# Attention scores from two float32r parts in place of three bf16 parts

## Chip, cores and metric

The kernel runs on one core of a Trainium2 chip. The metric is the device time of one execution in microseconds (us), as the median of the runs.

## What is computed

Four sequences of 1024 tokens, 128 numbers wide, go through a state-space layer and three attention layers with a mixture of experts behind the first and the third. Only the attention scores matter here. Per layer, sequence and head (16 heads of 8 numbers) the reference computes

```
scores = jnp.einsum('bhqd,bhkd->bhqk', q, k) / jnp.sqrt(jnp.asarray(hd, x.dtype))
attn = jax.nn.softmax(scores, axis=-1)
o = jnp.einsum('bhqk,bhkd->bhqd', attn, v)
```

Layers 0 and 2 are as shown. Layer 1 is masked (a query sees only keys up to itself), and its heads have 32 further rotary numbers that all heads share, so that its dot products run over 40 numbers. Inputs are float32, and the scores are needed to nearly float32 accuracy.

## The kernel before

**Parts.** A float32 score is made of bf16 products: q and k are each cut into three bf16 parts (step `qk_parts`, L1487 to 1502: two subtractions and a cast on POOL per 128x512 block), and the parts are stored several times over in DRAM (`q_parts`, `k_parts`; `rq_parts`, `rk_parts` for the rotary numbers) so that the six part products that matter lie along the contraction rows. In layers 0 and 2 a head takes 6 x 8 = 48 rows, and three more rows carry the negative row maximum of the query (its three parts, against rows of ones), 51 in all. Two heads lie in the two halves of the 128 rows of the tile RK (rows 0 to 50 and 64 to 114). In layer 1 a head takes two products of up to 128 rows each.

**Two passes over the scores.** A first product (`maximum`, L870, rows without the maximum) gives a 128x1024 tile of scores per block of 128 queries in two matmuls of 512 columns; DVE takes its row maximum, negated (L1294). A whole head is 8 such units. POOL cuts the 128x8 maxima into three bf16 parts (`max_cut`, L1517 to 1523), PE turns them (L976), ACT copies them out (L1126), and SP sends them by DMA into the rows of RK that are kept for them (`send`, L1681). The second product (`main`, L848 in layers 0 and 2; L845 and L846, two accumulating products, in layer 1) gives the transposed scores less the maximum, 128 keys x 512 queries at a time; ACT takes the exponential (L1135) into PB, and PE multiplies by V in float32 (`av`, L989): four main tiles per group, into the four 32-column groups of the array at once. In layer 1, tiles on the diagonal get a mask added by a bf16 matmul of 128 columns (L873 and L850).

**Order.** All engines follow one list of steps that a planner writes beforehand (`order_of_work`) with a table of costs in us per step (`COST`). The loop is a `score` step: two main tiles of 512 queries and, 26 steps ahead of where the main tiles will need it, one unit of the maximum (four units in three steps in layer 1). On PE the main tiles and the two matmuls of the unit alternate; the main tiles share three PSUM banks, the units have two tiles of two banks. In between the planner puts `av`, `send`, `spread` (results to W) and "side" steps: projections, norms, the experts, and q, k and v of the next layer, all of them in float32 on PE. Each engine works its steps strictly in this order, so PE stands still when the next product on its list waits for ACT or DVE.

**Slots.** RK holds the operands of several heads: 16 slots in layers 0 and 2, 6 in layer 1. `fetch` (L1615 to 1638, on SP) fills a slot by DMA once the main tiles of its last user are done: two DMAs in layers 0 and 2 (one of q, one of k), four to eight in layer 1. In layer 1 POOL also clears three rows with a memset (L1475) each time a slot is used again, waiting for the same main tile.

Of the kernel before, what the change touches and what calls it, by code (L numbers as in the profile page):

```python
# [7 lines left out]
F32 = mybir.dt.float32  # L8
BF16 = mybir.dt.bfloat16
I32 = mybir.dt.int32  # L10
ACT = mybir.ActivationFunctionType
ALU = mybir.AluOpType
# [22 lines left out]
class Gate:  # L35
# [15 lines left out]
    "qk_parts": (("POOL", 3.1), ("SP", 3.8), ("DMA", 2.0)), "rope": (("PE", 0.95),), "rope_mul": (("DVE", 0.7),),  # L51
    "rope_out": (("DVE", 0.7), ("ACT", 0.7)), "rope_parts": (("POOL", 3.1), ("SP", 6.0), ("DMA", 2.0)),
    "v": (("PE", 1.1),), "v_out": (("ACT", 1.2),), "max_cut": (("POOL", 1.0),),
    "send": (("PE", 0.25), ("ACT", 0.3), ("SP", 0.7), ("DMA", 2.2)), "os": (("ACT", 0.6),),
# [9 lines left out]
    "store": (("DVE", 0.7), ("SP", 0.7)), "fetch": (("SP", 1.4), ("DMA", 3.0)),  # L64
# [66 lines left out]
class Layer:  # L131


    def __init__(self, number):
        self.number, self.causal = number, number == 1
        if self.causal:
            self.mains = [(kt, hh, qh, max(0, 128 * kt - 512 * qh)) for kt in range(8) for hh in range(2)
                          for qh in range(kt // 4, 2)]
            self.q_seq, self.k_seq = ((0, 2), (1, 3), (4,)), ((2, 3), (1, 4), (0,))
            self.slots, self.scale = 6, 1.0 / float(np.sqrt(40.0))  # L140
        else:
            self.mains = [(kt, hh, qh, 0) for kt in range(8) for hh in (1, 0) for qh in range(2)]
            self.q_seq, self.k_seq = ((0, 3, 5), (1, 4), (2,)), ((0, 1, 2), (3, 4), (5,))
            self.slots, self.scale = 16, 1.0 / float(np.sqrt(8.0))
        self.n2 = len(self.mains)
        self.tiles = self.n2 * PAIRS

    def slot(self, u):

        return u % 6 if self.causal else (u + 4 * self.number) % 16  # L150
# [5 lines left out]
def user_before(L, u):  # L156

    ly = LAYERS[L]
    if u >= ly.slots:
        return L, u - ly.slots  # L160
    s = ly.slot(u)
    if L == 0 or (L == 1 and s < 2):
        return None
    if L == 1:
        return 0, max(v for v in range(UNITS) if LAYERS[0].slot(v) // 4 + 2 == s)
    return 1, max(v for v in range(UNITS) if LAYERS[1].slot(v) == 2 + s // 4)


def order_of_work():
# [58 lines left out]
    def qkv(L, b, t=0.0):  # L228

        ly = LAYERS[L]  # L230
        nq, nk = (sum(len(m) for m in x) for x in (ly.q_seq, ly.k_seq))
        yield from take("qkv")
        cleared = [t, t]
        for c in (2 * b, 2 * b + 1):
            for which in range(2):
# [5 lines left out]
                cleared[s] = parts("qk", L, b, c, which, 128, (nq, nk)[which], s, t1)  # L241
                yield t
            if ly.causal:
# [9 lines left out]
                cleared[s] = parts("rope", L, b, c, 2, 64, nq + nk, s, t1)  # L253
# [204 lines left out]
    def fetch():  # L458
# [8 lines left out]
        n = (2 if not ly.causal else 8 if u % H < ly.slots else 4) + (u < ly.slots)  # L467
        P.do("fetch", L, u, before=before, total=P.count(("slot", ly.slot(u)), 16 * n),
             zero=P.count("zero", 1) if ly.causal and u >= ly.slots else 0)
# [21 lines left out]
    def send():  # L491
        t, L, u = to_send.pop(0)
        sent[L, u] = P.do("send", L, u, banks=(P.misc(),), total=P.count(("sent", u % 4), 16), after=t)
# [25 lines left out]
    def score(h):  # L519
# [12 lines left out]
        for i in range(2):  # L532
            for t, (k, _) in mains[i:i + 1]:
                ly = LAYERS[L]
                kt, hh, qh, c0 = ly.mains[t % ly.n2]
                if kt == 0:
                    pe = max(pe, sent[L, 2 * (t // ly.n2) + hh])
                pe = max(pe, P.free[k]) + (0.22 if not ly.causal else 0.3 + (512 - c0) / 2400)
# [3 lines left out]
            for (Lu, u, qt), (k, _) in us:  # L542
                n = 128 * (qt + 1) if LAYERS[Lu].causal else 1024
                pe = max(pe, P.free[k]) if i == 0 else pe
                pe += n / 4800 if LAYERS[Lu].causal else 0.02 if mains else 0.22
# [74 lines left out]
M0, E0 = 96, 104  # L620


def build(nc, ins, out):
    P = order_of_work()
    steps, step_of = P.steps, P.step_of
    with ExitStack() as ctx:
# [3 lines left out]
        def sem(name):  # L630
# [10 lines left out]
        RK = sb("RK", [128, 12288])  # L641
        SC = sb("SC", [128, 2, 1280])
# [17 lines left out]
        nms = sb("nms", [24, 4, 128], BF16)  # L660
# [10 lines left out]
        rk = sb("rk", [128, 24])  # L671
        bank = [ctx.enter_context(nc.psum_tensor(f"bank{i}", [128, 512], F32))[:, :] for i in range(4)]
# [3 lines left out]
        KD = nc.dram_tensor("k_parts", (B, 6, 128, 1024), BF16, kind="Internal").ap()  # L676
        RQD = nc.dram_tensor("rq_parts", (B, 5, 32, 1024), BF16, kind="Internal").ap()
# [4 lines left out]
        RKD = nc.dram_tensor("rk_parts", (B, 5, 32, 1024), BF16, kind="Internal").ap()  # L682
# [5 lines left out]
                                          "w_l2", "gb", "idx", "rope", "tri", "rk")}  # L688
# [17 lines left out]
        nm_parts, zeroed, av_done = sem("nm_parts"), sem("zeroed"), sem("av_done")  # L706
# [7 lines left out]
        ZS, WS = RK[:, 0:4096], RK[:, 5632:9728].rearrange("p (t d) -> p t d", d=128)  # L714
        w_in, a_rep, b_rep, c_rep, wo_t = (RK[:, 4096 + 256 * i:4352 + 256 * i].rearrange("p (c n) -> p c n", c=2) for i in range(5))
        gsb, h4, bb = RK[:, 5376:5440], RK[:, 5440:5568], cols[:, 36:40]
# [20 lines left out]
        def slot(L, u, k, r0=0, r1=128):  # L737

            s, r = LAYERS[L].slot(u), 0
            o = 2048 * s + 512 * k  # L740
            if not LAYERS[L].causal:
                o, r = 4096 + 1024 * (s // 2) + 512 * k, 64 * (s % 2)
            return RK[r + r0:r + r1, o:o + 512].bitcast(BF16)

# [1046 lines left out]
```

## Time and profile before

| | |
|---|---|
| median of 3 runs | 2960.04 us (2950.39 to 2978.99) |
| profiled execution, its own time | 2960.04 us |
| its span in the trace | 2958.2 us |
| busy over the span: PE, DVE, ACT, POOL | 2478.0, 1859.9, 1752.5, 946.3 us |
| chain that ended last, largest shares | PE 31%, DVE 8%, ACT 5% |

The profiled execution is the median run, and 1.8 us of its time lie outside the span. PE is the tensor engine's products, PEld its weight loads, which lie beside the products. Durations of a single product contain the time to its result, so the work of a product in a stream is read from the distance between starts. A float32 product stands as two records in the trace, a bf16 product as one. The first main tile starts at 168.1 us, layer 1's at 1057.6 us, layer 2's at 1919.3 us, and the last main tile at 2811.1 us; what follows is the last sequence's experts and the store.

### The profile page before, as it was taken

What the parts mean: (1) busy time and instruction counts of PE and PEld (TensorE: products, weight loads), DVE (VectorE), ACT (ScalarE), POOL (GpSimd) and SP (SyncE); (2) the same over time, 40 slices, a digit from 0 to 9 for tenths busy, and PEclk for the clock granted to TensorE, in tenths of its full rate; (3) what the DMA queues carried; (4) which work ended last, traced back from release to release, by engine and by line L of the source; (5) the groups of instructions that cost most, each with busy time, mean ns of one, the idle gap of its engine ahead of it and who ended that gap; (6) DMA issues with size and microseconds to landing.
All of it is one profiled execution on the core that took longest, in us unless ns stands there. A gap on an engine that the chain in (4) does not pass through costs nothing.

```text
span 2958.2 us, 43878 instructions
## 1 busy us (share of the span) xinstructions
PE 2478.0 (84%) x15830; PEld 921.4 (31%) x15830; DVE 1859.9 (63%) x2684; ACT 1752.5 (59%) x3591; POOL 946.3 (32%) x1581
## 2 busy tenths in 40 slices
PE   2499988888988999889989999978989889989834
PEld 1222222222312344344434434312224224223224
DVE  6578986786787555445445545677975775786210
ACT  1058866766766655444545545468867767777611
POOL 4152022263254236437415124023031132223132
PEclk9579988998999999999999999989989989999757
DMA  2332012212322321340331122112113114203113
GB/s 68 126 107 63 27 29 67 75 45 68 91 66 65 96 58 39 105 132 26 96 93 62 55 60 64 31 44 63 36 40 120 44 32 124 61 13 101 60 45 120
DMA packets 152281, 200.83 MB, mean 68 GB/s; under 512 B 25201, under 2 KB 104945, under 8 KB 151889
## 3 DMA queue, kind: packets, MB, share of 16 engines
q1 hardware_dynamic: 133664, 137.14, 15.4%
q0 software_dynamic: 17536, 59.58, 6.6%
q8 instruction: 127, 2.08, 0.3%
q10 hardware_dynamic: 864, 1.30, 0.1%
q14 instruction: 90, 0.73, 0.1%
HBM read 136.47 MB, written 57.93 MB: 66 GB/s over the span
## 4 chain that ended last, share of the span: by engine, by line
PE 31%; DVE 8%; ACT 5%; DMA 3%; SPq 3%; issue 2%; POOL 1%; another core or an unknown queue 1%; ACTq 0%; POOLq 0%; DVEq 0%
PE bank L989 11%; DVE small L1294 6%; PE unit L870 5%; PE bank L848 4%; ACT PB L1135 3%; PE bank L845 2%; PE bank L846 2%; PE bank L1042 2%; PE bank L1052 2%; SPq L1629 1%; DMA RK<-rk_parts 1%; DMA WX<-in_experts,WI 1%; PE bank L943 1%; SPq L1632 1%; PE bank L1001 1%
## 5 line engine op out<-in xcount | busy, mean ns | idle before, releaser
L1294 DVE TENSOR_REDUCE small<-unit 128x1 f32<-128x1024 f32 (+7 forms) x1536 | 1589.1, 1064 | 700.4 <-PE unit L873 352.2
L1135 ACT ACTIVATE PB<-bank 128x512 f32<-128x512 f32 (+2 forms) x2816 | 1435.9, 573 | 742.6 <-PE bank L848 330.4
L870 PE MATMUL unit<-RK 48*128 48x512 bf16 (+4 forms) x2816 | 908.8, 385 | 159.6 <-DVE small L1294 101.7
L989 PE MATMUL bank<-PB,VP 128*32 128x512 f32 (+3 forms) x5632 | 819.4, 616 | 15.8 <-ACT PB L1135 8.5
L848 PE MATMUL bank<-RK 51*128 51x512 bf16 x2048 | 705.1, 404 | 94.0 <-ACT PB L1135 53.4
L870 PEld LDWEIGHTS unit<-RK 48*128 48x128 bf16 (+1 forms) x2816 | 213.3, 96 | 617.1 <-DVE small L1294 281.1
L848 PEld LDWEIGHTS bank<-RK 51*128 51x128 bf16 x2048 | 156.3, 95 | 561.8 <-ACT PB L1135 310.0
L1517 POOL CAST small<-small 128x8 bf16<-128x8 f32 x192 | 37.3, 194 | 838.5 <-DVE small L1294 741.2
L845 PE MATMUL bank<-RK 128*128 128x512 bf16 (+3 forms) x768 | 251.4, 330 | 8.0 <-ACT PB L1135 3.4
L846 PE MATMUL bank<-RK 128*128 128x512 bf16 (+3 forms) x768 | 251.4, 329 | 0.0
L1553 POOL DMA_INDIRECT WX<-in_experts,WI x120 | 114.9, 958 | 362.7 <-DVE XSB L1416 175.2
L989 PEld LDWEIGHTS bank<-PB,VP 128*32 128x32 f32 x5632 | 129.7, 111 | 248.3 <-issue 178.2
L1042 PE MATMUL bank<-XT,WX 128*128 128x128 f32 x720 | 112.2, 306 | 22.4 <-DMA WX<-in_experts,WI 20.2
L1042 PEld LDWEIGHTS bank<-XT,WX 128*128 128x128 f32 x720 | 97.4, 210 | 61.4 <-issue 38.3
L1052 PE MATMUL bank<-WX,HT 128*128 128x128 f32 x720 | 111.7, 295 | 2.0
L850 PE MATMUL bank<-maskb,identb 128*128 128x128 bf16 x512 | 112.7, 220 | 0.0
L1052 PEld LDWEIGHTS bank<-WX,HT 128*128 128x128 f32 x720 | 92.7, 198 | 57.0 <-ACT HT L1171 19.7
L1416 DVE COPY XSB<-bank 128x128 f32<-128x128 f32 x60 | 17.4, 289 | 146.6 <-PE bank L1052 146.4
L873 PE MATMUL unit<-maskb,identb 128*128 128x128 bf16 x512 | 108.8, 220 | 0.0
L1495 POOL TENSOR_TENSOR SC<-SC 128x512 f32<-128x512 f32 (+1 forms) x52 | 60.2, 1158 | 132.3 <-ACT SC L1106 94.7
L845 PEld LDWEIGHTS bank<-RK 128*128 128x128 bf16 x768 | 75.3, 98 | 85.7 <-issue 36.2
L1475 POOL MEMSET RK<- 3x1024 bf16 x58 | 54.9, 947 | 143.0 <-PE bank L850 138.2
(171 smaller groups left out, 1959.3 us busy)
## 6 DMA issues: line engine op xcount, KB each, us to landing
q_parts<-SC SPq DMA_DIRECT2D x136, 128.0 KB, 1.8
k_parts<-SC SPq DMA_DIRECT2D x136, 128.0 KB, 1.8
RK<-q_parts SPq DMA_DIRECT2D x128, 96.0 KB
RK<-k_parts SPq DMA_DIRECT2D x128, 96.0 KB
RK<-rq_parts SPq DMA_DIRECT2D x48, 192.0 KB
RK<-rk_parts SPq DMA_DIRECT2D x48, 192.0 KB
XSB<-x_sorted SPq DMA_DIRECT2D x40, 192.0 KB
y_sorted<-XSB SPq DMA_DIRECT2D x40, 192.0 KB, 3.9
```

What stands on the lines that cost most here:

```text
L845: e.matmul(bank[k][:, c0:512], slot(L, u, 1)[:, ks], slot(L, u, 0)[:, qs], start=True, stop=False)
L846: p = e.matmul(bank[k][:, c0:512], slot(L, u, 3)[:, ks], slot(L, u, 2)[:, qs], start=False, stop=not diag)
L848: p = e.matmul(bank[k][:, :], slot(L, u, 1, 0, 51)[:, ks], slot(L, u, 0, 0, 51)[:, qs], start=True, stop=True)
L850: p = e.matmul(bank[k][:, c0:c0 + 128], identb[:, :], maskb[:, 128:256], start=False, stop=True)
L870: p = e.matmul(unit[k // 2 - 2][:, c0:c1], slot(L, u, 0, 0, rows)[:, 128 * qt:128 * qt + 128], slot(L, u, 1, 0, rows)[:, c0:c1], start=Tru ...
L873: p = e.matmul(unit[k // 2 - 2][:, c1 - 128:c1], identb[:, :], maskb[:, 0:128], start=False, stop=True)
L989: p = e.matmul(bank[k][32 * j:32 * j + 32, c0:512], VP[:, 8 * (pr // 8) + kt, 9 * h:9 * h + 32], prob(L, t)[:, c0:512], start=(kt == 0), s ...
L1042: p = e.matmul(bank[k][:, 128 * f:128 * f + 128], expert(w)[0][:, 128 * f:128 * f + 128], sorted_t(M, b, j), start=True, stop=True)
L1052: p = e.matmul(bank[k][:, 0:128], HT[:, s.n % HTN, 128 * f:128 * f + 128], expert(w)[1][:, 128 * f:128 * f + 128], start=(f == 0), stop=(f ...
L1135: e.activation(prob(L, t)[:, c0:512], bank[k][:, c0:512], ACT.Exp, scale=LAYERS[L].scale).then_inc(bank_free[k], 1)
L1294: e.tensor_reduce(small[:, u % 4, qt:qt + 1], unit[k // 2 - 2][:, 0:128 * (qt + 1) if LAYERS[L].causal else 1024], AX.X, ALU.max, negate=T ...
L1553: e.indirect_dma_start(WX[:, k, 0:(642, 1024)[M]], None, ins["experts%d" % M], bass.IndirectOffsetOnAxis(WI[:, j:j + 1], 0)).then_inc(wloa ...
```

## The change

q and k are cut into two float32r parts each (the value rounded to that type, and the rest), which needs one subtraction in place of three operations. Three copies of each are stored, for the three part products high x high, high x low and low x high: 24 rows for 8 numbers, 120 rows for 40. With two rows for the two parts of the maximum a head takes 26 rows in layers 0 and 2 and 122 in layer 1. Layer 1's main tile is then one product instead of two. In layers 0 and 2 a head's keys are split into two halves of 512, each with its own copy of q, and lie in two of four 32-row quarters: a head takes two quarters, two heads all four. The main tiles are reordered so that the two tiles of a step use different key halves, and the two matmuls of a unit also use one half each. All of RK becomes float32r; the slots take more columns. A fetch has four DMAs in place of two in layers 0 and 2 (q twice, k's halves), two or four in place of four or eight in layer 1; a send has two DMAs in place of one in layers 0 and 2. The memset on POOL is gone. The transposed maxima (L976) are float32 in place of bf16. The planner's costs are adapted.

```diff
-    "store": (("DVE", 0.7), ("SP", 0.7)), "fetch": (("SP", 1.4), ("DMA", 3.0)),
+    "store": (("DVE", 0.7), ("SP", 0.7)), "fetch": (("SP", 2.4), ("DMA", 3.0)),
...
-            self.mains = [(kt, hh, qh, 0) for kt in range(8) for hh in (1, 0) for qh in range(2)]
+            self.mains = [(kt + 4 * (qh ^ r), hh, qh, 0, kt + r == 0, kt == 3 and r == 1) for kt in range(4) for r in range(2)
+                          for hh in (1, 0) for qh in range(2)]
...
-                pe = max(pe, P.free[k]) + (0.22 if not ly.causal else 0.3 + (512 - c0) / 2400)
+                pe = max(pe, P.free[k]) + (0.12 if not ly.causal else 0.08 + (512 - c0) / 2400)
...
-        RK = sb("RK", [128, 12288])
+        RK = sb("RK", [128, 12288], F32R)
-        QD = nc.dram_tensor("q_parts", (B, 6, 128, 1024), BF16, kind="Internal").ap()
+        QD = nc.dram_tensor("q_parts", (B, 3, 128, 1024), F32, kind="Internal").ap()
...
+        def q_of(L, u, g, r0, r1):
+
+            ly = LAYERS[L]
+            r, o = 0 if ly.causal else 64 * (ly.slot(u) % 2) + 32 * g, ly.place(u)[0]
+            return RK[r + r0:r + r1, o:o + 1024]
...
-                if ly.causal:
-                    e.matmul(bank[k][:, c0:512], slot(L, u, 1)[:, ks], slot(L, u, 0)[:, qs], start=True, stop=False)
-                    p = e.matmul(bank[k][:, c0:512], slot(L, u, 3)[:, ks], slot(L, u, 2)[:, qs], start=False, stop=not diag)
-                else:
-                    p = e.matmul(bank[k][:, :], slot(L, u, 1, 0, 51)[:, ks], slot(L, u, 0, 0, 51)[:, qs], start=True, stop=True)
+                half, rows, k0 = (0, M0 + 2, 128 * kt) if ly.causal else (kt // 4, 26, 128 * (kt % 4))
+                p = e.matmul(bank[k][:, c0:512], k_of(L, u, half, 0, rows)[:, k0:k0 + 128], q_of(L, u, half, 0, rows)[:, q0:q1],
+                             start=True, stop=not diag)
...
-                p = e.matmul(unit[k // 2 - 2][:, c0:c1], slot(L, u, 0, 0, rows)[:, 128 * qt:128 * qt + 128],
-                             slot(L, u, 1, 0, rows)[:, c0:c1], start=True, stop=not diag)
+                half, rows, k0 = (0, M0, c0) if ly.causal else (i, 24, 0)
+                p = e.matmul(unit[k // 2 - 2][:, c0:c1], q_of(L, u, half, 0, rows)[:, 128 * qt:128 * qt + 128],
+                             k_of(L, u, half, 0, rows)[:, k0:k0 + c1 - c0], start=True, stop=not diag)
...
-                    e.transpose(bank[k][0:24, 0:64].bitcast(BF16), pts[:, 0:24], identb[:, :]).then_inc(bank_full[k], 1)
+                    e.transpose(bank[k][0:16, 0:128], small[:, u % 4, 8:24], identf[:, :]).then_inc(bank_full[k], 1)
...
-                        e.memset(slot(L, u, 0, M0, M0 + 3), 0.0).then_inc(zeroed, 1)
...
-                    tick(e.tensor_tensor(x, x, sp[:, 0:512], ALU.subtract))
-                    behind()
-                    tick(e.tensor_copy(sp[:, 512:1024], x))
-                    behind()
-                    e.tensor_tensor(low, x, sp[:, 512:1024], ALU.subtract).then_inc(done, 1)
+                    e.tensor_tensor(x.bitcast(F32R), x, hi, ALU.subtract).then_inc(done, 1)
...
-                        e.dma_start(slot(L, u, 0, 0, 48), QD[b, :, rows, :]).then_inc(slot_sem[t], 16)
-                        e.dma_start(slot(L, u, 1, 0, 48), KD[b, :, rows, :]).then_inc(slot_sem[t], 16)
+                        for k in range(2):
+                            e.dma_start(q_of(L, u, k, 0, 24).bitcast(F32), QD[b, :, rows, :]).then_inc(slot_sem[t], 16)
+                            e.dma_start(k_of(L, u, k, 0, 24).bitcast(F32), KD[b, :, rows, 512 * k:512 * k + 512]).then_inc(slot_sem[t], 16)
```

In layer 0 the order on PE stays: main tiles (L848, now L856) and units (L870, now L879) alternate, two of each per step, then a group of `av` (L989, now L998). Two steps and a group, before:

```order
L848 MATMUL bank0<-RK 128x512
L870 MATMUL unit1<-RK 128x512
L848 MATMUL bank2<-RK 128x512
L870 MATMUL unit1<-RK 128x512
L870 MATMUL unit0<-RK 128x512
L848 MATMUL bank1<-RK 128x512
L870 MATMUL unit0<-RK 128x512
L848 MATMUL bank0<-RK 128x512
L989 MATMUL bank3<-PB,VP 32x512 x4
```

And the same place now:

```order
L856 MATMUL bank0<-RK 128x512
L879 MATMUL unit1<-RK 128x512
L856 MATMUL bank1<-RK 128x512
L879 MATMUL unit1<-RK 128x512
L879 MATMUL unit0<-RK 128x512
L856 MATMUL bank2<-RK 128x512
L879 MATMUL unit0<-RK 128x512
L856 MATMUL bank0<-RK 128x512
L998 MATMUL bank3<-PB,VP 32x512 x4
```

The first four rows are one step. Before, its four products lay in two row halves, two in each; now each of the four has a row quarter of its own.

At the start of layer 1, PE has two rows per main tile before (L845, L846), with a mask product behind the diagonal ones (L850) and behind units (L873):

```order
L870 MATMUL unit0<-RK 128x512
L845 MATMUL bank1<-RK 128x512
L846 MATMUL bank1<-RK 128x512
L850 MATMUL bank1<-maskb,identb 128x128
L870 MATMUL unit0<-RK 128x256
L873 MATMUL unit0<-maskb,identb 128x128
L845 MATMUL bank0<-RK 128x512
L846 MATMUL bank0<-RK 128x512
L845 MATMUL bank2<-RK 128x384
L846 MATMUL bank2<-RK 128x384
L850 MATMUL bank2<-maskb,identb 128x128
```

And now (L856 main tile, L859 and L882 masks):

```order
L879 MATMUL unit0<-RK 128x512
L856 MATMUL bank1<-RK 128x512
L859 MATMUL bank1<-maskb,identb 128x128
L879 MATMUL unit0<-RK 128x256
L882 MATMUL unit0<-maskb,identb 128x128
L856 MATMUL bank0<-RK 128x512
L856 MATMUL bank2<-RK 128x384
L859 MATMUL bank2<-maskb,identb 128x128
```

One product of each main tile is gone; of the 1024 mask products, 859 now stand right in front of a float32r product.

On SP, a pair of heads of layer 0 has two fetches, a `spread` (W and sums) and two sends (nms), before:

```order
L1636 DMA RK<-q_parts 48x1x1024
L1637 DMA RK<-k_parts 48x1x1024
L1636 DMA RK<-q_parts 48x1x1024
L1637 DMA RK<-k_parts 48x1x1024
L1661 DMA W<-OS 8x512 x4
L1662 DMA sums<-OS 4x512
L1681 DMA RK<-nms 3x8x128 x2
```

And now:

```order
L1631 DMA RK<-q_parts 24x1x1024
L1632 DMA RK<-k_parts 24x1x512
L1631 DMA RK<-q_parts 24x1x1024
L1632 DMA RK<-k_parts 24x1x512
L1631 DMA RK<-q_parts 24x1x1024
L1632 DMA RK<-k_parts 24x1x512
L1631 DMA RK<-q_parts 24x1x1024
L1632 DMA RK<-k_parts 24x1x512
L1655 DMA W<-OS 8x512 x4
L1656 DMA sums<-OS 4x512
L1676 DMA RK<-nms 2x8x128 x4
```

11 DMAs per pair became 17, in the same order of steps.

## Rows read from the trace of the kernel before

**Rows 1.** Busy us by stretch: start:end length, PE PEld DVE ACT POOL, PE clock, DMA share, GB/s

```profile
190.00:1060.00 870.00, 760.19 (x4782) 223.98 (x4774) 654.19 (x830) 615.09 (x1277) 293.04 (x491) 0.94 0.22 65
1060.00:1925.00 865.00, 785.62 (x5350) 353.13 (x5346) 451.73 (x782) 443.68 (x1005) 332.40 (x551) 0.98 0.23 69
1925.00:2805.00 880.00, 777.04 (x5010) 249.32 (x5010) 614.60 (x686) 638.47 (x1216) 208.56 (x414) 0.92 0.20 62
2805.00:2958.00 153.00, 62.94 (x344) 51.27 (x336) 14.55 (x56) 19.93 (x33) 42.69 (x44) 0.61 0.25 80
300.00:400.00 100.00, 91.29 (x624) 21.71 (x618) 89.86 (x83) 80.47 (x162) 10.92 (x42) 0.98 0.10 28
```

**Rows 2.** What PE waited for in layer 0 (two rows) and layer 1 (one row)

```profile
PE unit L870 <- DVE small L1294: 33.5, 57, 2.6
PE bank L848 <- ACT PB L1135: 24.9, 48, 2.8
...
PE unit L870 <- DMA RK<-rk_parts: 22.5, 8, 3.6
```

**Rows 3.** Timeline of PE in layer 0: start us, duration us, instruction, shapes, count

```profile
341.27 0.39 PE L848 MATMUL bank<-RK 51*128 51x512 bf16 x1
341.27 0.39 PE L870 MATMUL unit<-RK 48*128 48x512 bf16 x1
341.50 0.38 PE L848 MATMUL bank<-RK 51*128 51x512 bf16 x1
341.50 0.59 PE L870 MATMUL unit<-RK 48*128 48x512 bf16 x2
341.72 0.38 PE L848 MATMUL bank<-RK 51*128 51x512 bf16 x1
...
342.72 1.06 PE L989 MATMUL bank<-PB,VP 128*32 128x512 f32 x8
```

**Rows 4.** Timeline of PE in layer 1, two places

```profile
1061.65 0.38 PE L846 MATMUL bank<-RK 128*128 128x512 bf16 x1
1061.86 0.33 PE L845 MATMUL bank<-RK 128*128 128x384 bf16 x1
1062.02 0.33 PE L846 MATMUL bank<-RK 128*128 128x384 bf16 x1
...
1071.60 0.22 PE L846 MATMUL bank<-RK 128*128 128x128 bf16 x1
1071.65 0.22 PE L850 MATMUL bank<-maskb,identb 128*128 128x128 bf16 x1
1071.71 0.27 PE L870 MATMUL unit<-RK 128*128 128x256 bf16 x1
1071.82 0.22 PE L873 MATMUL unit<-maskb,identb 128*128 128x128 bf16 x1
```

**Rows 5.** Groups of the whole span: the second product of layer 1's main tiles

```profile
L846 PE MATMUL bank<-RK 128*128 128x512 bf16 (+3 forms) x768 | 251.4, 329 | 0.0
```

**Rows 6.** Timeline of PE: float32 and bf16 products with few columns, float32 products

```profile
437.20 1.96 PE L1011 MATMUL bank<-WT,ZT 128*128 128x12 f32 x16
...
453.67 0.40 PE L1023 MATMUL bank<-OHB,trib 128*128 128x56 bf16 x7
...
643.62 0.66 PE L890 MATMUL bank<-identf,Z 128*128 128x128 f32 x4
...
646.68 1.12 PE L943 MATMUL bank<-ZT,WT 128*128 128x512 f32 x2
```

**Rows 7.** Groups of layer 0: maxima on DVE, exponentials on ACT (count, busy us, mean ns)

```profile
L1294 DVE TENSOR_REDUCE small<-unit 128x1 f32<-128x1024 f32 (+2 forms) x503 | 582.3, 1190 | 170.0 <-PE unit L870 121.0 <-remote 22.0 <-PE unit L873 20.2
L1135 ACT ACTIVATE PB<-bank 128x512 f32<-128x512 f32 x1006 | 529.0, 604 | 186.7 <-PE bank L848 159.8 <-remote 19.6 <-issue 5.2
```

**Rows 8.** POOL's memset (groups), and issue times on SP (duration ns min/median/max)

```profile
L1475 POOL MEMSET RK<- 3x1024 bf16 x58 | 54.9, 947 | 143.0 <-PE bank L850 138.2
...
L1636 SPq DMA_DIRECT2D RK<-q_parts x128: 688/720/871, 124.4 to 2579.0; - x128
L1681 SPq DMA_DIRECT2D RK<-nms x192: 726/761/829, 157.9 to 2769.7; - x192
```

More of the change, by code:

```diff
@@ L8 @@
 F32 = mybir.dt.float32
+F32R = mybir.dt.float32r
 BF16 = mybir.dt.bfloat16
@@ L50 @@
     "turned": (("PE", 1.1), ("ACT", 0.7)), "qk": (("PE", 0.95),), "qk_out": (("ACT", 1.35),),
[L51 to L54, printed above, removed]
+    "qk_parts": (("POOL", 1.3), ("SP", 2.0), ("DMA", 2.0)), "rope": (("PE", 0.95),), "rope_mul": (("DVE", 0.7),),
+    "rope_out": (("DVE", 0.7), ("ACT", 0.7)), "rope_parts": (("POOL", 1.3), ("SP", 3.8), ("DMA", 2.0)),
+    "v": (("PE", 1.1),), "v_out": (("ACT", 1.2),), "max_cut": (("POOL", 0.5),),
+    "send": (("PE", 0.25), ("ACT", 0.3), ("SP", 1.3), ("DMA", 2.2)), "os": (("ACT", 0.6),),
     "spread": (("SP", 3.2), ("DMA", 2.2)), "rate_in": (("SP", 0.7), ("DMA", 2.5)), "rate": (("DVE", 1.0),),
@@ L160, in user_before @@
         return L, u - ly.slots
[L161 to L166, printed above, removed]
+    a, b = ly.place(u)
+    shared = [v for v in range(UNITS) if L and LAYERS[L - 1].place(v)[0] < b and LAYERS[L - 1].place(v)[1] > a]
+    return (L - 1, max(shared)) if shared else None
 def order_of_work():
@@ L240, in qkv @@
                 yield t1
-                cleared[s] = parts("qk", L, b, c, which, 128, (nq, nk)[which], s, t1)
+                cleared[s] = parts("qk", L, b, c, which, 128, 3, s, t1)
                 yield t
@@ L466, in fetch @@
             before = main_bank[before[0], lb.n2 * (before[1] // 2 + 1) - 1]
-        n = (2 if not ly.causal else 8 if u % H < ly.slots else 4) + (u < ly.slots)
-        P.do("fetch", L, u, before=before, total=P.count(("slot", ly.slot(u)), 16 * n),
-             zero=P.count("zero", 1) if ly.causal and u >= ly.slots else 0)
+        n = 2 + 2 * (u % H < ly.slots) + (u < ly.slots) if ly.causal else 4 + 2 * (u < ly.slots)
+        P.do("fetch", L, u, before=before, total=P.count(("slot", ly.slot(u)), 16 * n))
         to_fetch.pop(0)
@@ L492, in send @@
         t, L, u = to_send.pop(0)
-        sent[L, u] = P.do("send", L, u, banks=(P.misc(),), total=P.count(("sent", u % 4), 16), after=t)
+        sent[L, u] = P.do("send", L, u, banks=(P.misc(),), before=P.total.get(("sent", u % 4), 0), total=P.count(("sent", u % 4), 16 if LAYERS[L].causal else 32), after=t)
     def spread():
@@ L1123, in scalar @@
                     (k, n), = s.banks
-                    g.wait_ge(sent_sem[u % 4], s.more["total"] - 16)
+                    g.wait_ge(sent_sem[u % 4], s.more["before"])
                     g.wait_ge(bank_full[k], n)
-                    e.activation(nms[:, u % 4, :], bank[k][0:24, 0:64].bitcast(BF16), ACT.Copy).then_inc(bank_free[k], 1)
+                    e.activation(nms[:, u % 4, :], bank[k][0:16, 0:128], ACT.Copy).then_inc(bank_free[k], 1)
                 elif kind == "score":
@@ L1469, in gpsimd @@
                         tail = (ssm_x, b + 1)
-                elif kind == "fetch":
-                    L, u = a
-                    if s.more["zero"]:
-                        filled(g, [s.more["before"]])
-                        g.wait_ge(*tail)
-                        e.memset(slot(L, u, 0, M0, M0 + 3), 0.0).then_inc(zeroed, 1)
-                        tail = (zeroed, s.more["zero"])
                 elif kind == "ln_out" and not at_start(a[0], a[1]):
@@ L1488, in gpsimd @@
                     L, b, c, which = a
-                    x, sp, low = scratch(s.more["slot"], s.more["rows"])
+                    x, hi = scratch(s.more["slot"], s.more["rows"])
                     g.wait_ge(*tail)
@@ L1679, in sync @@
                     taken(g, s.banks)
[L1680 to L1681 removed]
+                    for k in range(1 if LAYERS[L].causal else 2):
+                        r = M0 if LAYERS[L].causal else 24
+                        e.dma_start(q_of(L, u, k, r, r + 2).bitcast(F32).rearrange("p (t c) -> p t c", t=8),
+                                    nms[:, u % 4, :].bitcast(F32)).then_inc(sent_sem[u % 4], 16)
                 elif kind == "store":
```

145 lines of the change are left out of this document (66 added, 79 removed).

## The prediction

> **What bounds the kernel now.** I read the busy times by stretch first, then what PE waited for, then PE's timeline at two places, then the groups. The stretches [rows 1] cut the span into layers 0, 1 and 2 (870, 865 and 880 us) and a tail of 153 us without main tiles. In all three layers PE is the fullest engine: 760, 786 and 777 us busy, 87%, 91% and 88%. But the distance to the next engine differs. In layer 1 DVE (452) and ACT (444) are half empty, so PE alone sets the time. In layers 0 and 2 DVE has 654 and 615 us of work and ACT 615 and 638, some 70 to 75%: PE leads by only 15%, and the waits [rows 2] show that PE there already stands still for DVE's maxima (33.5 us) and ACT's exponentials (24.9 us). So a microsecond taken from PE is worth about one in layer 1, and less than one in layers 0 and 2. How full the engines can be together is seen from 300 to 400 us, a stretch with little side work [rows 1]: PE 91%, DVE 90%, ACT 80%.
>
> The timeline [rows 3] shows a cycle of layer 0. At 341.27 a main tile and a matmul of a unit start together, one in each row half; the next two follow at 341.50, the next at 341.72. So a pair in the two halves takes 0.22 us, as one product of 512 columns does in layer 1 [rows 4], and a step of four products takes two pairs, 0.45 us. The `av` group, four float32 products in four column groups (8 records), takes 1.06 us, no more than one float32 product of 512 columns alone, 1.12 us [rows 6]: four groups of the array do run at once there.
>
> **Part 1: four row quarters in layers 0 and 2.** The four products of a step lie in four quarters. If they run as the pairs do, a step takes one distance, 0.22 us, instead of two: 0.225 us less in each of 512 steps (1024 main tiles, two a step), 115 us of PE per layer. No row shows four row groups at once, nor a float32r product. The bounds for its streaming are the bf16 row, 0.22 us for 512 columns, and the float32 row, (1.12 - 0.17)/0.22 = 4.3 times that (0.17 is the time to the result, 0.39 less 0.22). I take the bf16 row: a float32 product stands as two records because it carries the full value, while float32r keeps so much less that the kernel must store the rest as a second part; two parts do what three of bf16 did.
>
> PE's work falls to 760 - 115 = 645 us in layer 0 and 662 in layer 2, so there the three engines stand level: 645, 654, 615 and 662, 615, 638. The cover of the saving is then DVE, whose 1190 ns per unit [rows 7] do not change. With nobody clearly ahead in an order that is fixed, I take the fullest engine at 85%, between today's 87% and what more coupling would cost: 654/0.85 = 769 us for layer 0 and, with 4 us from part 3, 666/0.85 = 784 for layer 2. That is -101 and -96 us.
>
> The Trainium skill ("TensorE: Matmul & The Clock Gate", section "Measured speedup vs the span model") gives four row tiles of 512 columns a measured gain of 3.07 instead of 4. By that a step would take 0.22 x 4 / 3.07 = 0.29 us, an estimate, which leaves 0.16 us a step, 82 us of PE per layer, and a total some 50 us above mine. No row here shows four row tiles, so I keep the distance of the pair.
>
> **Part 2: one product instead of two in layer 1.** 768 products go [rows 5]. Their distances are 0.21 to 0.22, 0.16, 0.11 and 0.05 us for 512, 384, 256 and 128 columns [rows 4]; by the code 384 have 512 columns and 128 each of the others: 84 + 41 = 125 us. Against this stand the weight loads. A bf16 load is hidden even behind a mask product: 1071.65 to 1071.71 with the next load inside [rows 4]. The float32 load shows where products are short: 16 records in 1.96 us, less 0.26 for the last, is 0.113 us each, where seven bf16 records take 0.40 in all [rows 6]. A float32r weight is as wide in memory as a float32 one. Behind products of 256 columns and more such a load stays hidden; behind a mask product of 0.053 us it sticks out by 0.06 us. 859 of the mask products stand right before a float32r product: 0 us if float32r loads like bf16, 52 us if like float32. I take the second, the nearer row. PE's work becomes 786 - 125 + 52 + 4 = 717 us; DVE and ACT stay far below, so at today's 91% the layer takes 788 us: -77.
>
> The Trainium skill (the same page, section "Weight-path perf modes — Fast Weight Load (FWL) and DoubleRow") says that the fast weight load is only used for types other than FP32, and it does not name float32r. The trace agrees for bf16 and float32 (0.05 against 0.113 us). If float32r counts as FP32, the rule gives my 52 us; if not, the total is lower by about 57.
>
> **Part 3: the rest.** The 192 transposes of the maxima become float32: four float32 transposes take 0.66 us [rows 6], about 0.12 each, against 0.05 in bf16: 4 us per layer, counted above. POOL loses two of three operations per cut, half of each `max_cut` and 58 memsets of 947 ns that also held its queue [rows 8]. POOL is 24 to 38% busy [rows 1] and hardly waited for, so I cost this at nothing; the gain could be 10 us in layer 1. On SP a pair of heads gets four more fetch DMAs of 0.72 us and two more sends of 0.76 us [rows 8], 4.4 us more in the 27 us that a pair of layer 0 takes (16 steps of 870/512 us). That is hidden as long as the maxima arrive in time: a head's last unit runs 26 - 15 = 11 steps, some 16 us, before its first main tile. Fetches carry 288 instead of 192 KB in layers 0 and 2, and the same bytes in layer 1; with DMA at 0.20 to 0.23 [rows 1] I cost it at nothing, and leave the 22.5 us that layer 1 waits for rotary rows [rows 2]. The head of the kernel and the tail do not touch scores: nothing.
>
> **Sum.** The profiled execution took 2960.0 us (span 2958.2), and it is the median run. -101 - 77 - 96 = -274, so 2686; I say 2685. Its own range: at best PE's full 115 us come back twice, divided by the clock of 0.94 and 0.92 [rows 1], and loads are free (-134 in layer 1): -380, 2580. At worst of the plain case the levelled engines reach 80% and layer 1 returns 60: about 2800.
>
> **Rivals.**
> *Loads in series.* If the four loads of a step go one after the other at the float32 price, 4 x 0.113 = 0.45 us, the step takes as long as before, and only layer 1 gains: 2960 - 77 + 8 = 2891. For it: only bf16 loads, at half the price, are seen beside products of the other half. Against it: the first products in both halves start at the same 341.27 [rows 3], so their loads did not queue by 0.05 us.
> *Slow float32r products (slower than before).* Place: every score product. With r times the bf16 time, layers 0 and 2 change by 512 x (0.22r - 0.45) each, layer 1 by 125(r - 2) for the main tiles and 125(r - 1) for the units, whose columns are as many. Together 475r - 836: above about r = 1.7 the kernel loses. At r = 2 it is +114 us, some 3075; at the float32 row's 4.3 it is over 4100 us. For it: every 4-byte product in the trace runs at 4.3. Against it: the two parts, as said.
> *Maxima arrive late.* If 11 steps shrink with the faster steps to some 13 us and a send stands behind eight fetches (5.8 us) and a spread (5 DMAs), a main tile waits 2 us at each of 64 pairs: 130 us given back, 2815. Against it: PE waits for no send today.
> *The clock.* It was granted at 0.94 with PE 87% busy and at 0.61 in the tail with 41% [rows 1]; it is at one of two levels, 1.2 or 2.4 GHz, at each moment. PE would be busy 84% of the shorter layers, so I expect no drop; at 0.90 PE's 650 us grow by 28 per layer, which lies inside the plain range.
>
> **Numbers.** Plain case 0.62; loads in series 0.17; slow products 0.10; late maxima 0.07; better than 2600 0.04. A measurement of this kernel tells about 1% (30 us) from no change. All but the slow products are faster: 0.90, less 0.04 for series loads that also lose part of layer 1: faster 0.86, same 0.04, slower 0.10. The range takes in the series case and leaves out the slow one and the best corner: 2600 to 2900.
>
> **What would show it.** Right: in layers 0 and 2 four score products start within 0.02 us and the next four 0.22 us later; layer 1 has one product per main tile at the same distances, with 0.11 us from a mask product to the product behind it; the layers take about 770, 790 and 785 us; DVE is the fullest engine in layer 0. Wrong: products 0.11 us apart in a step (series loads), distances above 0.22 us for 512 columns (slow products), PE waiting for DMA into RK from nms (late maxima), or unchanged layers 0 and 2 with four products at once, which would mean that DVE and ACT, not PE, set the time all along.

## The result, and the profile after

The changed kernel takes 3435.7 us (median of 12 runs, 3415.1 to 3470.4) against 2957.9 us of the kernel before (12 runs, 2950.4 to 2979.0): a ratio of 1.161, 95% interval 1.157 to 1.164. It is slower by 16%, where I had forecast 2685 us. The profiled execution has a span of 3442.0 us, 483.8 more than before.

First, where the time is. The stretches run from the first main tile of layer 0 to the first masked main tile of layer 1, from there to its last one, and on to the last main tile of layer 2. Columns as in [rows 1]. Before:

```profile
168.10:1058.10 890.00, 778.41 (x4874) 230.45 (x4874) 667.29 (x848) 628.65 (x1304) 303.41 (x508) 0.94 0.22 67
1058.10:1919.10 861.00, 782.86 (x5328) 352.28 (x5327) 446.84 (x777) 440.48 (x998) 332.40 (x551) 0.98 0.23 69
1919.10:2811.10 892.00, 787.21 (x5060) 251.28 (x5059) 620.49 (x691) 645.79 (x1231) 208.56 (x414) 0.92 0.20 61
```

After, the same three and the stretch that answers to the last of [rows 1]:

```profile
188.50:1276.30 1087.80, 992.66 (x4862) 344.22 (x4863) 670.69 (x844) 632.19 (x1301) 245.60 (x341) 0.71 0.19 60
1276.30:2183.10 906.80, 805.66 (x4557) 419.51 (x4556) 441.48 (x776) 427.81 (x998) 206.42 (x309) 0.91 0.22 67
2183.10:3299.30 1116.20, 1021.24 (x5060) 373.19 (x5060) 627.73 (x691) 650.90 (x1231) 177.67 (x282) 0.67 0.17 54
...
300.00:400.00 100.00, 93.76 (x395) 25.23 (x398) 57.53 (x50) 53.99 (x107) 2.37 (x12) 0.50 0.07 22
```

Layer 0 lost 198 us, layer 2 224, layer 1 46; the first main tile comes 20 us later, and the tail is 4 us shorter: 484 in all. DVE and ACT have the work they had (671 and 632 us in layer 0, against 667 and 629). What differs beside PE is the clock: 0.71 and 0.67 where 0.94 and 0.92 had been granted. From 300 to 400 us it is 0.50 from end to end, the lower of its two levels (1.2 GHz), though PE's records fill 94% of that stretch; before, 91% went with 0.98 [rows 1]. The clock line of the page, 40 slices of the span, shows the same, low in the two layers with row quarters and high in layer 1. After, and then before:

```profile
PEclk9565557967867789998999898576558557766756
```

```profile
PEclk9579988998999999999999999989989989999757
```

What that costs is seen best in products that the change does not touch. The `av` products (L998 after, L989 before; columns: length, PE and PEld busy with counts, clock, DMA share, GB/s) are the same 2040 records in each of layers 0 and 2. After:

```profile
188.50:1276.30 1087.80, 402.50 (x2040) 46.82 (x2040) 0.71 0.19 60
...
2183.10:3299.30 1116.20, 429.79 (x2040) 48.40 (x2040) 0.67 0.17 54
```

Before:

```profile
168.10:1058.10 890.00, 290.35 (x2040) 41.83 (x2040) 0.94 0.22 67
...
1919.10:2811.10 892.00, 301.50 (x2040) 42.26 (x2040) 0.92 0.20 61
```

They take 112 and 128 us more: 240 of the 422 us that these layers lost, in unchanged work.

PE is busy with the score products of the two layers for 933 us, 161 more than the 771 before. In a stretch at the higher clock from end to end it needs 0.186 us for one (36.37 us for 196), and needed 0.175 before (columns: length, PE and PEld busy with counts, the other engines, clock, DMA share, GB/s; a second stretch of each gives 0.181 and 0.178). After, then before:

```profile
608.70:697.40 88.70, 36.37 (x196) 14.89 (x196) 0.00 (x0) 0.00 (x0) 1.00 0.31 89
```

```profile
208.40:382.50 174.10, 90.44 (x516) 22.51 (x516) 0.00 (x0) 0.00 (x0) 0.00 (x0) 1.00 0.16 51
```

For the 4030 score records of the two layers this difference makes some 15 to 40 us, an estimate from these stretches. The rest of the 161 us is put down to the clock, the only other thing that changed for them.

PE's timeline after, in the stretch at 0.50 and at a place with the higher clock, answers to [rows 3]:

```profile
341.45 1.93 PE L998 MATMUL bank<-PB,VP 128*32 128x512 f32 x8
343.32 0.79 PE L856 MATMUL bank<-RK 26*128 26x512 f32 x1
...
343.92 0.62 PE L856 MATMUL bank<-RK 26*128 26x512 f32 x1
...
612.01 0.49 PE L879 MATMUL unit<-RK 24*128 24x512 f32 x1
612.01 0.49 PE L856 MATMUL bank<-RK 26*128 26x512 f32 x1
612.01 0.50 PE L879 MATMUL unit<-RK 24*128 24x512 f32 x1
612.02 0.50 PE L856 MATMUL bank<-RK 26*128 26x512 f32 x1
612.35 0.39 PE L879 MATMUL unit<-RK 24*128 24x512 f32 x1
```

The four quarters do start together (612.01). But the next product starts 0.34 us later at the higher clock (612.01 to 612.35) and 0.60 at the lower one (343.32 to 343.92), not 0.22. These are places where nothing but PE itself holds the next product; where it also waits for a bank to come free, it takes up to 0.50. The first four stand behind an `av` group or another whole-array product nearly everywhere, so the distance without such a product in front is not seen. An `av` group takes 1.93 us at the lower clock instead of 1.06. From 300 to 400 us DVE, which I had expected to be the fullest, waits for PE:

```profile
DVE small L1300 <- PE unit L879: 44.2, 28, 2.5
```

Layer 1, which answers to [rows 4]:

```profile
1601.36 0.23 PE L859 MATMUL bank<-maskb,identb 128*128 128x128 bf16 x1
1601.40 0.48 PE L879 MATMUL unit<-RK 120*128 120x512 f32 x1
1601.72 0.40 PE L856 MATMUL bank<-RK 122*128 122x512 f32 x1
1601.95 0.39 PE L879 MATMUL unit<-RK 120*128 120x512 f32 x1
```

A float32r product of 512 columns right behind a mask takes 0.32 us to the next start (1601.40 to 1601.72), where the bf16 products of [rows 4] took 0.22. One that stands behind 512 columns takes 0.23 (1601.72 to 1601.95): there the load is hidden. The loads themselves (PEld, at the higher clock) take 0.18 us in float32r; the bf16 products of [rows 3] had theirs in 0.09. After, then before:

```profile
612.01 0.18 PEld L856 LDWEIGHTS bank<-RK 26*128 26x128 f32 x1
```

```profile
341.27 0.09 PEld L870 LDWEIGHTS unit<-RK 48*128 48x128 bf16 x1
```

The late head of the kernel is one wait, in the first steps, for the spread of the maxima behind the first fetches (total us, times, longest us):

```profile
PE bank L856 <- DMA RK<-nms: 24.1, 1, 24.1
```

### The profile page after: what moved, and what is told of

Same layout as the page of the kernel before. It is cut to its first block, busy times and chain, and to the rows that moved or that the text cites. A ratio compares the mean times of both kernels' runs of the same rounds, so it can differ in the third digit from the quotient of the medians.

```text
span 3442.0 us, 41845 instructions
## 1 busy us (share of the span) xinstructions
PE 2941.9 (85%) x15062; PEld 1227.0 (36%) x15062; DVE 1861.1 (54%) x2676; ACT 1750.4 (51%) x3591; POOL 731.4 (21%) x1036
## 4 chain that ended last, share of the span: by engine, by line
PE 42%; ACT 5%; DMA 5%; DVE 3%; SPq 2%; issue 2%; POOL 1%; another core or an unknown queue 1%; ACTq 0%; POOLq 0%; DVEq 0%
PE bank L998 16%; PE bank L856 11%; PE unit L879 6%; ACT PB L1144 4%; DMA RK<-rk_parts 3%; DVE small L1300 2%; PE bank L1051 2%; PE bank L1061 1%; PE bank L859 1%; PE unit L882 1%; PE bank L952 1%; DMA WX<-in_experts,WI 1%; PE bank L985 1%; ACT L1144 1%
## 5 line engine op out<-in xcount | busy, mean ns | idle before, releaser
L856 PE MATMUL bank<-RK 26*128 26x512 f32 (+3 forms) x2816 | 1192.6, 580 | 182.4 <-ACT PB L1144 122.6
L879 PE MATMUL unit<-RK 24*128 24x512 f32 (+4 forms) x2816 | 1049.2, 576 | 108.3 <-DVE small L1300 53.2
L998 PE MATMUL bank<-PB,VP 128*32 128x512 f32 (+3 forms) x5632 | 1072.6, 803 | 22.0 <-ACT PB L1144 17.7
L856 PEld LDWEIGHTS bank<-RK 26*128 26x128 f32 (+1 forms) x2816 | 513.4, 233 | 859.3 <-issue 423.9
L879 PEld LDWEIGHTS unit<-RK 24*128 24x128 f32 (+1 forms) x2816 | 449.0, 234 | 500.4 <-issue 291.3
L1512 POOL CAST small<-small 128x8 fp32r<-128x8 f32 x192 | 37.9, 198 | 1361.7 <-DVE small L1300 1358.7
L998 PEld LDWEIGHTS bank<-PB,VP 128*32 128x32 f32 x5632 | 141.4, 124 | 272.5 <-issue 194.1
L859 PE MATMUL bank<-maskb,identb 128*128 128x128 bf16 x512 | 122.9, 240 | 0.0
L882 PE MATMUL unit<-maskb,identb 128*128 128x128 bf16 x512 | 120.3, 238 | 0.0
L1153 ACT ACTIVATE OS<-bank 128x512 f32<-128x512 f32 x96 | 57.3, 597 | 113.2 <-PE bank L998 113.0
L1496 POOL TENSOR_TENSOR SC<-SC 128x512 fp32r<-128x512 f32 (+1 forms) x52 | 66.2, 1273 | 229.1 <-ACT SC L1115 197.1
L1135 ACT ACTIVATE nms<-bank 16x128 fp32r<-16x128 f32 x192 | 47.8, 260 | 113.3 <-PE bank L985 113.1
L859 PEld LDWEIGHTS bank<-maskb,identb 128*128 128x128 bf16 x512 | 52.0, 101 | 60.0 <-issue 40.7
```

Of the source, the lines that this page charges most:

```text
L856: p = e.matmul(bank[k][:, c0:512], k_of(L, u, half, 0, rows)[:, k0:k0 + 128], q_of(L, u, half, 0, rows)[:, q0:q1], start=True, stop=not diag)
L859: p = e.matmul(bank[k][:, c0:c0 + 128], identb[:, :], maskb[:, 128:256], start=False, stop=True)
L879: p = e.matmul(unit[k // 2 - 2][:, c0:c1], q_of(L, u, half, 0, rows)[:, 128 * qt:128 * qt + 128], k_of(L, u, half, 0, rows)[:, k0:k0 + c1 ...
L882: p = e.matmul(unit[k // 2 - 2][:, c1 - 128:c1], identb[:, :], maskb[:, 0:128], start=False, stop=True)
L998: p = e.matmul(bank[k][32 * j:32 * j + 32, c0:512], VP[:, 8 * (pr // 8) + kt, 9 * h:9 * h + 32], prob(L, t)[:, c0:512], start=first, stop= ...
L1153: e.activation(OS[:, pr % 2, :], bank[k][:, :], ACT.Copy).then_inc(bank_free[k], 1)
```

## The experiments

Two theories: the clock (with four products at once PE finishes its scores too early, streams too little, and is granted 1.2 GHz), and the float32r products themselves (a load that is not hidden: 0.45 us per step whatever the layout, 0.10 us more in layer 1). The 0.45 us of the second theory were read at 639.65 to 640.10 us, where the next product also waits for a bank that DVE (L1420) frees. The layer times in this table are from each run's profile, in the order layer 0, 1, 2, with the granted clock. Only the ratios carry an interval; each is to the kernel before on the same chip.

| kernel | ratio to before | layer 0 | layer 1 | layer 2 |
|---|---|---|---|---|
| before | 1 | 890 at 0.94 | 861 at 0.98 | 892 at 0.92 |
| changed | 1.161 (1.157 to 1.164) | 1088 at 0.71 | 907 at 0.91 | 1116 at 0.67 |
| e1, halves | 1.090 (1.081 to 1.099) | 994 at 0.85 | 914 at 0.90 | 999 at 0.83 |
| e2, filler | 1.132 (1.126 to 1.138) | 1045 at 0.89 | 924 at 0.90 | 1054 at 0.86 |
| e3, two bf16 parts | 1.020 (1.007 to 1.033) | 992 at 0.76 | 776 at 0.94 | 944 at 0.81 |
| e4, before with bf16 `av` | 0.958 (0.952 to 0.965) | 873 at 0.67 | 810 at 0.93 | 851 at 0.66 |
| e5, bf16 parts in halves | 0.974 (0.969 to 0.978) | 897 at 0.92 | 770 at 0.96 | 903 at 0.90 |
| e6, masks last | 1.170 (1.163 to 1.177) | 1076 at 0.73 | 927 at 0.92 | 1119 at 0.67 |
| e7, e3 with filler | 1.018 (1.014 to 1.021) | 956 at 0.93 | 792 at 0.93 | 951 at 0.91 |

**e1: two halves instead of four quarters in layers 0 and 2**, still float32r, the halves padded with zero rows, 12 slots.

```
-                half, rows, k0 = (0, M0 + 2, 128 * kt) if ly.causal else (kt // 4, 26, 128 * (kt % 4))
+                half, rows, k0 = (0, M0 + 2 if ly.causal else 42, 128 * kt)
-            self.slots, self.scale = 16, 1.0 / float(np.sqrt(8.0))
+            self.slots, self.scale = 12, 1.0 / float(np.sqrt(8.0))
```

> The changed kernel with layers 0 and 2 laid out in two row halves again (42 rows per head, the 16 extra rows zero; 12 slots), still float32r, layer 1 as changed. Theory A (the clock: with four products at once PE has too little to stream and is granted 1.2 GHz): clock in layers 0 and 2 back above 0.9, these layers near 870 to 900 us, total 2900 to 3000 us. Theory B (float32r products themselves: the load of the next weights is not hidden outside the full array, 0.45 us from product to product): the distance stays 0.45 us in a half, a step takes 0.9 us, layers 0 and 2 above 1000 us, total above 3200 us.

```profile
380.97 0.50 PE L879 MATMUL unit<-RK 40*128 40x512 f32 x1
380.97 0.50 PE L856 MATMUL bank<-RK 42*128 42x512 f32 x1
381.31 0.40 PE L879 MATMUL unit<-RK 40*128 40x512 f32 x1
...
381.54 0.39 PE L879 MATMUL unit<-RK 40*128 40x512 f32 x1
...
383.69 0.64 PE L998 MATMUL bank<-PB,VP 128*32 128x512 f32 x4
```

3234 us, some 200 less than the changed kernel: a layout that streams twice as long for the same scores is faster. The second pair comes 0.34 us behind the first, against 0.22 in bf16 [rows 3], so the load shows in halves too. But the third pair comes only 0.23 us behind the second (381.31 to 381.54): the load shows once, behind an `av` group or a wait, and is hidden behind a pair. Both theories get a share, and neither forecast holds whole: the clock is at 0.85 and 0.83, not above 0.9, and a step does not take 0.9 us.

**e2: the changed kernel with useless work added**, one bf16 product of 128 rows and 512 columns per unit in layers 0 and 2, overwritten by the next product.

```
+                if not ly.causal and i == 0:
+                    g.wait_ge(pool_init, 1)
+                    e.matmul(unit[k // 2 - 2][:, 0:512], identb[:, :], FILL, start=True, stop=True)
```

> The changed kernel with one more product per unit in layers 0 and 2: a bf16 product of 128 rows and 512 columns of constants into the unit's bank, which the real product then overwrites; 1024 more products. Theory A: more to stream brings the clock in layers 0 and 2 from 0.71 and 0.67 to above 0.85 and the kernel gets faster by doing more: below 3300 us. Theory B: PE is the fullest engine and gets 1024 x 0.22 us more: 3550 to 3700 us.

The stretches of layer 0, and of 300 to 400 us:

```profile
187.60:1232.40 1044.80, 968.38 (x5257) 354.72 (x5347) 668.95 (x844) 655.80 (x1301) 245.18 (x341) 0.89 0.20 63
...
300.00:400.00 100.00, 96.56 (x598) 31.06 (x609) 78.55 (x67) 78.72 (x148) 3.66 (x19) 1.00 0.09 29
```

3359 us, not the forecast 3300 or less; but 512 more products per layer, and the kernel is faster by 77 us. The clock from 300 to 400 us goes from 0.50 to 1.00, and DVE gets through 79 us of work in that stretch instead of 58. Beside the added products only the clock differs there.

**e3: the two parts in bf16**, in the quarters as they are; the third part that bf16 needs is left out.

```
-        RK = sb("RK", [128, 12288], F32R)
+        RK = sb("RK", [128, 24576], BF16)
...
-                    e.tensor_tensor(x.bitcast(F32R), x, hi, ALU.subtract).then_inc(done, 1)
+                    e.tensor_tensor(low, x, hi, ALU.subtract).then_inc(done, 1)
```

> The changed kernel, same rows, quarters and order, with both parts in bf16 instead of float32r (the third bf16 part is left out, so scores keep some 16 bits). Theory A: the clock stays low in layers 0 and 2 (0.5 to 0.75), these layers 1000 to 1100 us; only layer 1 gains, 100 us: total 3200 to 3400 us. Theory B: products in a quarter 0.22 us apart, clock back, layers 0 and 2 near 780 us: total 2600 to 2750 us.

```profile
437.09 0.39 PE L856 MATMUL bank<-RK 26*128 26x512 bf16 x1
437.09 0.39 PE L879 MATMUL unit<-RK 24*128 24x512 bf16 x1
437.10 0.38 PE L856 MATMUL bank<-RK 26*128 26x512 bf16 x1
437.10 0.59 PE L879 MATMUL unit<-RK 24*128 24x512 bf16 x2
437.32 0.38 PE L856 MATMUL bank<-RK 26*128 26x512 bf16 x1
...
649.90 0.60 PE L879 MATMUL unit<-RK 24*128 24x512 bf16 x1
...
650.30 0.63 PE L879 MATMUL unit<-RK 24*128 24x512 bf16 x1
```

And the score products in a stretch at the higher clock:

```profile
356.90:483.20 126.30, 56.36 (x380) 14.89 (x380) 0.00 (x0) 0.00 (x0) 1.00 0.09 25
```

3027 us, between the two forecasts. At the higher clock bf16 quarters follow each other at 0.23 us (437.09 to 437.32), float32r ones at 0.34; at the lower one at 0.40 and 0.60. So 0.11 and 0.20 us of the latter are load. PE needs 0.148 us per score product at the higher clock, less than the 0.175 of the kernel before. Layer 1 takes 776 us, 131 less than with float32r. But layers 0 and 2, at 0.76 and 0.81, are still slower than before: without any float32r the layout in quarters brings the clock down.

**e4: the kernel before with weights and V in bf16 in its `av` products**, each then one record instead of two. Nothing of the change is in it; the `av` sums are those of bf16 operands.

```
-        VP = sb("VP", [128, NT, 168])
+        VP = sb("VP", [128, NT, 168], BF16)
-            return PB[:, t % NPB, :]
+            return PB[:, t % NPB, 0:256].bitcast(BF16)
```

> The kernel before with the weights and V in bf16 for the av products (scores untouched; the products with V keep bf16 accuracy), so that PE streams 0.22 instead of 0.85 us per group. Theory A: taking PE work away lowers the clock in layers 0 and 2 of this kernel as well, below 0.8, and gives back at least half of the 400 us saved: 2750 to 3000 us. Theory B (no float32r here): clock stays above 0.9, total 2550 to 2700 us.

```profile
169.10:1042.10 873.00, 775.59 (x3850) 244.18 (x3853) 669.48 (x848) 633.00 (x1304) 301.81 (x508) 0.67 0.22 68
...
300.00:400.00 100.00, 95.45 (x457) 21.12 (x457) 88.36 (x76) 80.19 (x161) 10.31 (x42) 0.50 0.11 31
```

The same drop in the kernel before: with half of each `av` group's records gone, 300 to 400 us is at 0.50, layer 0 at 0.67. The layer's PE busy time is 776 us, where 778 stood with twice the `av` records: what was taken out came back as slower products. (2844 us is still 4% below before.)

**e5: e3's two bf16 parts in e1's two halves**; the third part is left out as there.

> The changed kernel with its two parts in bf16 (the third part of a bf16 split is left out) and layers 0 and 2 in two row halves of 42 rows a head, two products of 512 columns side by side, the other rows zero. Clock theory (the quarters finish a step's scores too early and the engine streams too little): halves stream twice as long per unit as quarters, so the granted clock of layers 0 and 2 goes back to about 0.90 to 0.95 (0.76 and 0.81 with the same two parts in quarters), layers 0 and 2 take 880 to 900 us each (992 and 944 there), layer 1 keeps its 776, in all about 2870 us, below before. Theory of the float32r products themselves: with bf16 there is no load to pay for in either form, so halves only add streaming: layers 0 and 2 at or above 992 and 944 us, in all 3030 us or more.

```profile
165.10:1062.00 896.90, 792.43 (x4866) 227.68 (x4865) 669.15 (x846) 626.20 (x1302) 239.86 (x337) 0.92 0.17 49
1062.00:1831.90 769.90, 674.62 (x4558) 290.00 (x4556) 441.23 (x776) 413.36 (x998) 207.40 (x314) 0.96 0.17 49
```

2890 us, forecast 2870. Against e3, layers 0 and 2 stream their scores in twice the time and take 137 us less together, at 0.92 and 0.90. (Like e1 it also has twelve slots and the main tiles in the order of before; e7 keeps those of e3.) It is 2.6% below the kernel before; all of that comes from layer 1, which has one bf16 product where there were two.

**e6: the changed kernel with the mask products of a step behind all its score products**, so that at most one float32r load a step stands behind a mask product.

```
-                    p = e.matmul(bank[k][:, c0:c0 + 128], identb[:, :], maskb[:, 128:256], start=False, stop=True)
+                    masks.append((k, bank[k][:, c0:c0 + 128], 128))
...
+                    for k, o, m in masks:
+                        e.matmul(o, identb[:, :], maskb[:, m:m + 128], start=False, stop=True).then_inc(bank_full[k], 1)
```

> The changed kernel with the mask products of a step all behind its score products, so that one float32r load a step instead of one a mask stands behind a bf16 product. Theory that the float32r load shows where it follows a mask product (0.10 us more than before at each of 859 masks of layer 1): layer 1 goes from 907 us to about 840 to 850, layers 0 and 2 stay at about 1090 and 1116, in all about 3370 us. Clock theory alone: layer 1 (clock 0.91) was slow through the clock and not through the loads, so it stays within 10 us of 907, in all within 1% of the changed kernel.

```profile
1665.80 0.50 PE L858 MATMUL bank<-RK 122*128 122x512 f32 x1
1666.14 0.40 PE L882 MATMUL unit<-RK 120*128 120x512 f32 x1
1666.37 0.40 PE L858 MATMUL bank<-RK 122*128 122x512 f32 x1
```

The stretch of layer 1:

```profile
1264.60:2191.60 927.00, 800.80 (x4554) 413.02 (x4553) 442.87 (x776) 415.43 (x998) 206.29 (x309) 0.92 0.21 65
```

A miss: layer 1 takes 927 us, not 840 to 850. The timeline shows where a load is seen: a product right behind an `av` group takes 0.34 us (1665.80 to 1666.14), the one behind it 0.23 (1666.14 to 1666.37). Over the trace of layer 1 of the changed kernel, at the higher clock and without waits, the load adds 0.10 us to each of 671 products right behind a mask, 0.12 to 144 behind `av`, and 0.02 to 374 behind 512 columns. Here 97 are left behind a mask, but others now stand behind a wait or 128 columns, and PE's busy time only falls from 806 to 801 us. Its idle time grows from 101 to 126: a diagonal tile is now handed on only behind the step's score products, and PE waits longer for exponentials (11.1 us at main tiles, 2.1 in the changed kernel) and maxima (40.7 us at units, 33.9 there). So the load is a price of what stands in front of a product, and this order paid in waits what it saved in loads. That is read from the traces and was not tried by itself.

**e7: e3 with e2's added product.**

> The changed kernel with its two parts in bf16 in row quarters (the third part of a bf16 split is left out), and in layers 0 and 2 one bf16 product of 128 rows and 512 columns of constants added per maximum unit, 512 a layer, whose result the next product overwrites: about 113 us of streaming more per layer, which with the quarters' 113 us is about what the kernel before streams for its scores. Clock theory: the granted clock of layers 0 and 2 rises from 0.76 and 0.81 to 0.90 or more, and they take 890 to 930 us (992 and 944 without the added products), in all about 2930 us. Theory that the quarters or their sixteen slots hold these layers up in themselves: the added products only add, layers 0 and 2 at 1000 us or more, in all 3060 us or more.

```profile
183.40:1139.50 956.10, 869.89 (x5348) 262.92 (x5349) 662.53 (x844) 647.23 (x1301) 242.66 (x341) 0.93 0.17 50
```

```profile
424.08 0.38 PE L859 MATMUL bank<-RK 26*128 26x512 bf16 x1
424.39 0.39 PE L884 MATMUL unit<-FB,identb 128*128 128x512 bf16 x1
424.72 0.39 PE L885 MATMUL unit<-RK 24*128 24x512 bf16 x1
...
425.04 1.16 PE L1016 MATMUL bank<-WT,W 128*128 128x128 f32 x8
```

3015 us. The clock rises to 0.93 and 0.91 as forecast, and layer 0 gains 36 us with 512 more products in it, which the rival excluded. PE's busy time there grows by 11 us only (859 to 870) for 512 products of some 0.32 us, 164 us in all. But the layer takes 956 us and not 890 to 930, and layer 2 does not gain. Where products change between quarters and the whole array, 512 columns take 0.31 to 0.33 us (424.08, 424.39, 424.72, 425.04) and not 0.22, twice for each added product; e5, whose halves need none, has 77 us less of PE work in that layer.

## Why the prediction was wrong

**The step of 0.22 us (part 1) failed.** I wrote: "If they run as the pairs do, a step takes one distance, 0.22 us, instead of two." With bf16 parts they do: at the higher clock the next row starts 0.23 us behind a row of four (e3). With float32r all four start together as well, but the next product comes 0.34 us later (0.60 at the lower clock, 0.40 in bf16). The pair of [rows 3] was bf16, and its distance showed how long columns stream, with a load of 0.09 us that hides; it could not show how soon a float32r weight is ready, whose load takes 0.18. The 115 us of PE per layer were not saved either way: at the higher clock PE needs 0.186 us per score product, 0.175 before and 0.148 with bf16 quarters, which in 2034 products is up to 22 us lost with float32r and some 55 gained with bf16. Why bf16 quarters gave only half of the 115 was not tried. The rival of loads in series is not the cause: the first four starts are within 0.01 us, and their loads lie side by side (four of 0.18 us from 612.01 on). The Trainium skill ("TensorE: Matmul & The Clock Gate", section "Measured speedup vs the span model") gives four row tiles 3.07 times the rate of one. In e3 at the higher clock a row of four bf16 quarters takes 0.23 us to the next, where one product takes 0.22: nearly four times the rate, and the measurement decides. The 50 us that I gave for that figure come to about 70 by part 1's own working.

**"So I expect no drop" (the clock) failed, and it decided the sign.** I took PE's busy share as the measure and found 84% enough. The profile after has PE at 91 and 94% busy at 0.71 and 0.50. That the clock is a cause and not a companion is shown by e2 (more work, less time), e4 (less work in the kernel before, 0.94 to 0.67), e5 against e3 (the same products laid out to stream longer, 137 us less) and e7 (164 us of products added, 11 us more of PE's time). PE's busy time in layers 0 and 2 grew by 448 us, the layers by 422. Of this, 240 us are `av` products, and some 120 to 145 of the 161 us of score products go with the clock too (estimate from the stretches at 1.00); the loads have the other 15 to 40. The remaining 47 us, in all other products, are not split. My rival "the clock" put 28 us per layer on a drop to 0.90; it fell to 0.71 and 0.67, and the layers lost 198 and 224 us.

**The load behind a mask (part 2) was mis-sized, and a mask is not its only place.** I charged 0.06 us behind 859 mask products and nothing elsewhere, 52 us. Measured: 0.10 us behind a mask, and 0.12 behind an `av` group, for which I had charged nothing; behind 512 columns the load hides, as I had said. Layer 1 takes 907 us with float32r and 770 with bf16 (e5), 137 us, of which the clock (0.91 against 0.96) has a part that I did not separate. The removed product gave 861 - 770 = 91 us and not 125: in e5 PE is busy 108 us less (783 to 675) and idle 17 more (78 to 95). -91 + 137 = +46 is the layer. The Trainium skill (the same page, section "Weight-path perf modes — Fast Weight Load (FWL) and DoubleRow") keeps its fast load for types other than FP32; float32r goes with FP32 here: 0.18 us a load at the higher clock, as a float32 load takes (0.19), against 0.09 in bf16.

**What held.** Float32r streams at the bf16 rate: 0.23 us is the distance for 512 columns where the load hides (1601.72 to 1601.95), so slow float32r products, my rival with the right sign, are not the cause. DVE and ACT kept their work, and POOL and SP were rightly costed at nothing, but for the head: the first sends stand behind the first fetches of sixteen slots, and the first main tile comes 20 us late (5 in e1 and 3 early in e5, with twelve). That is the rival of the late maxima, at one place instead of 64; it was read from the trace and not tried by itself.

## What to carry to other kernels

Before packing or shortening PE's work, look at what clock the stretch has and what will be left to stream: a PE that is busy by its records can stand at half clock, and then every product on it, the untouched ones first, pays. A distance measured for one type holds for the columns, not for the weight load; where weights change at each product, 4-byte weights cost on top wherever what stands in front is too short to hide them. A distance read at one place may hold a wait: look at many places, and at what ended the wait. To find out whether the clock is the cause, add useless products: if the kernel gets faster, it is.

## What the runs showed of the hardware that I had not expected

- Work can be removed and time not: e4 took half the `av` records out of the kernel before, and PE's busy time in layer 0 went from 778 to 776 us as the clock went from 0.94 to 0.67.
- The reverse: in e2 an added 512 products per layer brought 300 to 400 us from 0.50 to 1.00 and the kernel from 3436 to 3359 us.
- A float32r load shows behind an `av` group, a mask or a wait: 0.20 us at the lower clock (0.60 against 0.40), 0.10 to 0.12 at the higher (0.34 against 0.23 in quarters). Behind a pair in halves (e1) or 512 columns (layer 1) the distance is 0.23 us.
- Four bf16 products in four row quarters run at nearly four times the rate of one (e3: 0.23 us from one row of four to the next at the higher clock).
- A change between row quarters and whole-array products costs about 0.10 us each way (e7: 0.31 to 0.33 us where 512 columns take 0.22).
